# Layer norm and transposes of the second half of the tokens moved ahead of the attention units, with twelve of layer 0's weight tiles coded into buffers of their own

**Profiler page.** The page is one execution under the profiler, slowest core; times in us unless marked ns, Lnnn a source line. Parts: engine busy times, 40 slices in busy tenths (PEclk is TensorE's granted clock), DMA queues, the critical chain, the costliest instruction groups (busy, mean ns, idle before and its releaser), DMA issues.

```text
span 1723.8 us, 19272 instructions; the slowest of 8 cores (1706.6 to 1723.8 us)
## 1 busy us (share of the span) xinstructions
PE 1668.9 (97%) x7824; PEld 756.5 (44%) x7824; DVE 481.0 (28%) x636; ACT 355.6 (21%) x381; POOL 100.5 (6%) x86
## 2 busy tenths in 40 slices
PE   3998999999899999999999999999999999999998
PEld 2443444444344444444444444444444444444443
DVE  5129887899760000000000112330000000000010
ACT  2216675667300000000010001330000000000000
POOL 2001111111000000000011110000000000001010
PEclk9999788899999999999999999999999999999999
DMA  8904114111261111111122332240111111123241
GB/s 199 175 24 118 30 38 69 43 31 32 92 196 39 48 37 37 37 37 37 37 86 86 110 98 56 75 128 25 37 43 44 37 37 37 37 61 110 61 145 38
DMA packets 48662, 116.69 MB, mean 68 GB/s; under 512 B 5312, under 2 KB 21824, under 8 KB 48448
## 3 DMA queue, kind: packets, MB, share of 16 engines
q1 hardware_dynamic: 41376, 92.39, 18.0%
q0 software_dynamic: 4896, 14.69, 5.4%
q10 hardware_dynamic: 2304, 8.39, 1.5%
HBM read 113.36 MB, written 16.78 MB: 75 GB/s over the span
## 4 chain that ended last, share of the span: by engine, by line
PE 88%; DVE 6%; issue 3%; ACT 1%; DMA 1%; DVEq 0%; SPq 0%; ACTq 0%
PE ps L433 64%; PE ps L322 11%; PE ps L383 5%; PE ps L390 2%; PE ps L419 2%; DVE mem L688 2%; PE ps L340 2%; PE ps L348 2%; DVE w L648 1%; DVE wo_sb L708 1%; PE ps L311 0%; DVE n L675 0%; DVE bnd L683 0%; DVE stats_sb L604 0%; DMA xt<-x_tm 0%
## 5 line engine op out<-in xcount | busy, mean ns | idle before, releaser
L433 PE MATMUL ps<-h_sb,kr 128*128 128x512 f16 x5120 | 1105.4, 379 | 2.2 <-DVE po L744 2.2
L433 PEld LDWEIGHTS ps<-h_sb,kr 128*128 128x128 fp8e4 x5120 | 500.9, 98 | 606.5 <-issue 2.6
L448 ACT ACTIVATE h_sb<-ps,tcols_sb 128x1024 f16<-128x1024 f32 x128 | 142.5, 1113 | 1043.9 <-PE ps L433 825.1
L760 DVE TENSOR_SCALAR kr<-kr 128x1024 int32<-128x1024 int32 x80 | 61.3, 768 | 894.7 <-DMA kr<-k1t 692.3
L322 PE MATMUL ps<-xn_sb,w 128*128 128x512 f16 x1024 | 234.5, 390 | 8.8 <-ACT h_sb L448 7.1
L322 PEld LDWEIGHTS ps<-xn_sb,w 128*128 128x128 fp8e4 x1024 | 101.9, 100 | 137.5 <-issue 39.0
L383 PE MATMUL ps<-xn_sb,kq_sb 128*128 128x512 f16 x512 | 128.7, 410 | 1.3 <-issue 1.3
L825 POOL TENSOR_TENSOR accb<-accb,xr 128x1024 f32<-128x1024 f32 x16 | 37.6, 2348 | 1205.0 <-DMA xr<-x_fm 1205.0
L383 PEld LDWEIGHTS ps<-xn_sb,kq_sb 128*128 128x128 bf16 x512 | 52.6, 104 | 68.5 <-issue 38.6
L688 DVE TENSOR_TENSOR_SCAN mem<-mask_sb,bnd 128x1024 f32<-128x1024 bf16 x32 | 74.1, 2316 | 5.4 <-DVE bnd L683 5.2
L390 PE MATMUL ps<-xn_sb,wv 128*128 128x512 f16 x256 | 67.0, 410 | 0.0
(11 more groups left out here) (79 smaller groups left out, 517.2 us busy)
## 6 DMA issues: line engine op xcount, KB each, us to landing
kr<-k1t SPq DMA_DIRECT2D x64, 512.0 KB, 3.8
xt<-x_tm SPq DMA_DIRECT2D x16, 512.0 KB, 9.6
k0r<-k0t SPq DMA_DIRECT2D x64, 128.0 KB, 2.3
k0r<-k0b SPq DMA_DIRECT2D x64, 128.0 KB, 3.2
acc_d<-ob SPq DMA_DIRECT2D x8, 1024.0 KB, 5.1
kr<-k2t SPq DMA_DIRECT2D x16, 512.0 KB, 4.9
accb<-acc_d SPq DMA_DIRECT2D x16, 512.0 KB, 5.9
xr<-x_fm SPq DMA_DIRECT2D x16, 512.0 KB, 7.0
```

What stands on the lines that cost most here:

```text
L433: mm = e.matmul(ps[:, half * 512:half * 512 + 512], lhsT=w[:, kc, :], rhs=h[:, kc, half * 512:half * 512 + 512], start=(kc == 0), stop=(kc ...
L448: e.activation(out, bank(key), AF.Relu, scale=scale).then_inc(drained[U[key][1]], 1)
L760: e.tensor_scalar(w, w, 7, PM1, op0=ALU.logical_shift_left, op1=ALU.bitwise_xor).then_inc(r_kr, 1)
```

**Starting point.**

| what | value |
| --- | --- |
| time, three runs | 1718.35 us median (1713.88 to 1718.73) |
| profiled execution, its own time and its span | 1725.43 us, span 1723.8 us |
| spans of cores 0 and 1; granted clock | 1723.8 and 1723.5 us; 0.979 |
| spans of cores 2 to 7; granted clock | 1706.6 to 1712.3 us; 0.991 to 0.996 |
| granted clock of core 0, 120 to 170, 170 to 320, 320 to 370 us | 1.00, 0.79 to 0.81, 0.92 |
| granted clock of core 2, 120 to 170, 170 to 220, 220 to 320 us | 1.00, 0.90, 1.00 |
| TensorE busy of 50 us, 170 to 220 us, core 0 and core 2 | 44.75 and 41.36 us |
| TensorE busy of 50 us, 220 to 270 us, core 0 and core 2 | 50.00 and 47.43 us |
| busy over the span, core 0: TensorE, VectorE, ScalarE | 97%, 28%, 21% |
| one coding (`diff0`) on VectorE: at 124 us, and in the units | 0.42 + 0.42 + 0.29 us, and 0.42 + 1.30 + 0.29 us |
| one transposed token tile on TensorE in the units | 0.70 us |

**Task.**

```python
xn = _layernorm(x, axis=-1)
# attention: no scores, a running sum over chunks of 64 tokens
key, value, query = xn @ Wk + bk, xn @ Wv + bv, xn @ Wq + bq
key_phase = tanh(key @ Wkp + bkp) * phase_scale
query_phase = tanh(query @ Wqp + bqp) * phase_scale
mem_real = cumsum(value * cos(key_phase))        # within 64 tokens
mem_imag = cumsum(value * sin(key_phase))
retrieved = (mem_real * cos(query_phase) + mem_imag * sin(query_phase)) / sqrt(1024)
attn = xn + (layernorm(retrieved) * ln_g + ln_b) @ Wo + bo
# ffn: weights are booleans, read as +1 and -1
h = s0 * dense(k0, concat([xn, -xn]))            # 2048 -> 4096
h = s1 * dense(k1, relu(h) * 2)                  # 4096 -> 4096
ffn = s2 * dense(k2, relu(h) * 2)                # 4096 -> 1024
out = x + attn + ffn
```

**Change tried.** Token tiles 8 to 15 get their statistics between the evacuations of the two halves of the q fusion, and their norms and transposes between the second half and the bias product of q. Their loads wait for the bias product of k instead of that of q, and they land in 16 KB to 48 KB of the h1 buffer, where the k weights were. Twelve new buffers `w0k`, in memory that the first token tiles have left, take the coded layer 0 tiles 8 to 19; six of these are coded between the norms. A wait (`r_red`) is added in `turns`, and one (`r_xntm`) before the load of Wo goes.

```diff
-UNIT_XT = {7 + i: 8 + i for i in range(8)}
+NK = 20
 # bank_uses
+    for g in range(8, NG):
+        use(("xt", g), 4 + g % 4)
     use(("bias", "q"), 0)
     for u in range(NU):
-        if u in UNIT_XT:
-            use(("xt", UNIT_XT[u]), 4 + u % 2)
 # build
     xt = [sb(f"xt{g}", [128, 1024], F32, O_RET + 4096 * g if g < 7 else O_TMP + 26624 if g == 7
-             else O_H1 + 32768 + 4096 * (g - 8)) for g in range(NG)]
+             else O_H1 + 16384 + 4096 * (g - 8)) for g in range(NG)]
+    w0k = [sb(f"w0k_{i}", [128, 8, 128], FP8, O_RET + 16384 + 1024 * i) for i in range(NK - NS)]
+    def w0_of(n):
+        return w0k[n - NS] if NS <= n < NK else w0[n % 3]
 # pe_prog: layer0 reads w0_of(n)
+            if w == "q":                       # after its second half, before its bias product
+                for g in range(8, NG):
+                    transpose_x(g)
-            if u in UNIT_XT:
-                transpose_x(UNIT_XT[u])
 # act_prog
         for w in "kq":
             fuse_evac(w, 0)
+            if w == "q":
+                ln_rstd(2, 8, 16)
             fuse_evac(w, 1)
+        for g in range(8, NG):
+            xt_evac(g)
...
-            if u == 4:
-                ln_rstd(2, 8, 16)
-            if u + 1 in UNIT_XT:
-                xt_evac(UNIT_XT[u + 1])
 # dve_prog
             e.wait_ge(d_k0[n % 3], 32 * (n // 3 + 1))
-            if n >= 3:
-                full(e, ("l0", (n - 3) // 32, (n - 3) % 32))
-            w = w0[n % 3][:].rearrange("p k n -> p (k n)").bitcast(I32)
+            if NS <= n < NK:
+                e.wait_ge(r_xntm, 8)
+            elif n >= 3:
+                k = NS - 1 if NK <= n < NK + 3 else n - 3
+                full(e, ("l0", k // 32, k % 32))
+            w = w0_of(n)[:].rearrange("p k n -> p (k n)").bitcast(I32)
...
         for w in "kq":
             fuse_evac(w, 0)
+            if w == "q":
+                for g in range(8, NG):
+                    ln_stats(g)
             fuse_evac(w, 1)
+            if w == "q":
+                for g in range(8, 10):
+                    ln_norm(g)
+                for g in range(10, NG):
+                    ln_norm(g)
+                    diff0(g - 2)
             bias_add(w)
 # turns
+            if u:
+                e.wait_ge(r_red, u)
...
-        for n in range(NS, NS + 3):
-            diff0(n)
         turns(0)
         for u in range(NU):
-            if u < 4:
-                ln_stats(8 + 2 * u)
-                ln_stats(9 + 2 * u)
-            if 5 <= u < 13:
-                ln_norm(u + 3)
...
             memory(u)
-            if u in UNIT_L0 and UNIT_L0[u] + 3 < 32:
+            if NS + 6 + u < NK + 3:
+                diff0(NS + 6 + u)
+            if u in UNIT_L0 and NK + 3 <= UNIT_L0[u] + 3 < 32:
                 diff0(UNIT_L0[u] + 3)
 # pool_prog
             if u == 12:
-                e.wait_ge(r_xntm, 16)
 # sp_prog
-        full(e, ("bias", "q"))
+        full(e, ("bias", "k"))
         for g in range(8, NG):
             load_x(g)
```

More of the change, by code:

```diff
@@ L321, in layer0 @@
                 for kc in range(8):
-                    mm = e.matmul(ps[:, half * 512:half * 512 + 512], lhsT=w0[n % 3][:, kc, :],
+                    mm = e.matmul(ps[:, half * 512:half * 512 + 512], lhsT=w0_of(n)[:, kc, :],
                                   rhs=xn_t(kc, 2 * gr + half), start=(kc == 0), stop=(kc == 7))
```

**After the run.** Run time stayed within half a per cent, up by 0.30%.

The changed kernel took 1721.17 us (median of 20 runs) where the kernel before, run beside it, took 1716.53 us: ratio 1.0030, 95% interval 1.0021 to 1.0038. It is slower by about 4.6 us. In some runs of every kernel the cores of a die ran slower and the time was over 1.5% longer; the ratios leave these runs out.

A forecast was written before the change was run, and what follows sets the result against it. From 107 to about 255 us TensorE was taken to set the pace, fed by VectorE. Terms +15.5 - 8.6 - 5.5 = +1.4 us gave 1719.8 us, predicted as 1720 us, range 1708 to 1731.

The forecast's parts named there:

- the sum: Whole kernel: +15.5 us for the later first unit, -8.6 for two waits, -5.5 for eight transposes, together +1.4 us.
- within 0.3%: Whole kernel: the case that the time changes by no more than 0.3% either way, chance 0.41.
- slower: Whole kernel: the case that the time grows by over 0.3%, chance 0.30.
- a gain of a microsecond: Cores 2 to 7, at a higher clock, wait some 11 us in the units and come out about a microsecond ahead.
- The late start: Before the units: TensorE follows the norms' 2.0 us steps and starts the first unit at about 140.5 instead of 125.0: +15.5 us.
- The two waits: Inside the units: TensorE's waits of 5.59 us for layer 0's weights and 3.04 for a normed tile go: -8.6 us.
- the transposes: Inside the units: eight transposes of some 0.7 us each leave TensorE: about -5.5 us.
- should not hold TensorE again: First units: VectorE loses statistics, 1.7 us per token tile, and eight norms of 0.81 us, so it no longer delays TensorE.
- Cores 0 and 1 end last: Whole kernel: cores 0 and 1, at 0.81 of the clock for some 170 us, finish last and set 1719.8 us.
- A nearly idle TensorE comes back at a lower clock: After the thin stretch before the units: TensorE may return at a lower clock, against a faster result; no size given.
- the faster side: Thin stretch before the units: cores 0 and 1 escape part of their low clock, time about 1709 us; over 0.3% faster, chance 0.29.

**Why the prediction was right, and where its sum was wrong.**

The prediction gave 1720 us with 1708 to 1731 as the range, no clear change as the likeliest case, and +1.4 us as the sum. Measured were 1721.17 us and +4.6 us, a ratio of 1.0030 (1.0021 to 1.0038). The level and the range hold; the direction of the sum holds; its size is a third of what came. Part of the hit is luck. The forecast stood on 1718.35 us for the kernel before, which came out at 1716.53 beside the changed kernel, and the change was 3.2 us larger than forecast, so that two errors nearly cancelled in the 1720 us. The ratio of 1.0030 lies on the very bound between "within 0.3%", given 0.41, and "slower", given 0.30. And for the cores that ended last, those at full clock, the forecast had been a gain of a microsecond, where they lost 6.

**The main cause** is the order of the work inside the change, and not the moving ahead as such. Two places cost, and each was isolated by undoing it. With the six codings of layer 0 tiles taken out from between the norms and done behind the bias of q, the median span of cores with a mean clock of 0.984 or more fell from 1715.5 to 1708.5 us. With only the 2 MB load of Wo issued in unit 1 instead of unit 12, so that the value weights of unit 16 do not run behind it, it fell to 1712.2. With both, it fell to 1705.7, which is below the 1709.5 of the kernel before. With statistics, norms and transposes moved ahead but the coding part left out, it was 1709.8, level with the kernel before.

In VectorE's time this reads as follows. Nearly the same VectorE work is done, only earlier, and VectorE, which had next to no idle time within the units, loses more there than it gains ahead of them. On these cores the stretch from the bias of k to the last unit grew from 328.6 to 333.8 us, of which VectorE's work is 294.8 and 295.1. Its idle time ahead of the units fell by 9.4 us, as the statistics fill the gaps between evacuations; at the first tanh it rose by 6.0 (1.7 to 7.7 us), and later in the units by 8.3 (7.3 to 15.6 us), of which about 3 are a second wait for tanh in the first units; 5.8 went again with Wo's early load.

**The late start: +15.5 us forecast.** Right in mechanism: the norms took steps of 2.0 us because a coding of 1.27 us stood behind each, and TensorE could only follow. The first unit began 16.9 us later on core 6 (125.55 to 142.44) and 20.5 later on core 0, where 3 us had been lost earlier, at 30 to 60 us, at a lower clock (0.82). What is left above the forecast, 1.4 to 1.9 us, is the last transposed tile (1.01 us) and the 1.26 us between the bias product and the first unit, of which the sum had counted less than a microsecond together. The trace of before shows the second of them too, as 1.30 us.

**The two waits and the transposes: -8.6 and -5.5 us forecast.** These did come back to TensorE. On core 6 unit 16's k product began at 263.42 us in the changed kernel and at 265.30 before: the late start of 16.9 us was more than made good in sixteen units. Core 6 had more waits to lose than core 0, 13.7 us (5.6 for layer 0's weights and 8.1 for normed tiles). With them the sum in TensorE's time is +16.9 - 13.7 - 5.5 = -2.3 us, and -1.9 came. Up to this point the prediction's way of counting was right to half a microsecond.

**The step that failed** was to end the sum there, in TensorE's time. The prediction began by saying that TensorE sets the pace in this stage, and it concluded that VectorE, relieved of statistics and norms, "should not hold TensorE again". What TensorE made up, it could not keep. GpSimd issues the value weights in step with VectorE's units, and VectorE was still 5.3 us behind, so TensorE met an empty buffer in unit 16 and waited 4.8 us on core 6 and 7.2 on core 0. VectorE then waited for its tanh in turn. Undoing that by the early load of Wo gave 4.7 us of the stretch back, not the 8 to 10 us that TensorE's wait and its slow clock behind it would be worth. And with the coding part left out TensorE waited for the same weights, 5.3 to 7.7 us, but VectorE had no gap above 0.6 us behind it, and the kernel was level with the one before. The missing term of the sum was thus VectorE's own delay. A sign of it stood in the trace of before: on core 6 VectorE has no idle time above 0.9 us from 131 us to the end of the units, while TensorE waits 20 us in all for normed tiles, coded weights and evacuations. That VectorE alone sets the pace is not shown, though: with the codings behind the bias of q the gain was 7.0 us, where VectorE's idle time had promised 5.

**Cores 0 and 1 end last.** The sum was made for the slowest cores of one profile, at 0.81 of the clock for some 170 us, and the others were to come out 1 us ahead. Such a pair was in none of the 17 runs of the changed kernel that the ratio rests on. Cores at full clock set the time, and they came out 6 us behind (median 1709.5 to 1715.5 us). Taking such a pair as the usual end of the kernel hid the cores on which VectorE has next to no idle time. That no pair showed up after the change is not shown to be its doing: later, on another chip, 5 of 19 runs of the kernel before had one and 1 of 11 of the changed kernel.

**A nearly idle TensorE comes back at a lower clock.** Named as what stands against the faster side, and it came: between 127 and 150 us the granted clock of the cores was 0.50 to 0.65, and the first k and q products took 5.0 to 6.4 us instead of 3.6. With dummy products between the transposes the median core at full clock fell by 2.7 us, but the products ran at full rate on one core of eight only, so what the low clock cost stays open.

**What to carry to other kernels.**

Before moving work off a loop, find the engines that have next to no idle time in it, and sum the change for each of them, from a common point to the end of the loop. Where two are nearly without gaps, as VectorE and TensorE here, their idle times alone do not say which one limits; undoing one wait at a time does. Work moved ahead is only free if it fits in gaps that engine already has, and what stands directly before the loop delays its first result: put into the wait for that result what does not feed it, as the codings here. When one engine catches up and another does not, look at which loads are issued by the slower one: they become the next wait.

**What the runs showed of the hardware.**

TensorE's clock fell to half in the middle of the kernel from a single wait. Length of a stretch, busy time of GpSimd, granted clock, DMA share and GB/s, changed kernel, core 0:

```profile
265.00:270.00 5.00, 1.72 (x2) 1.00 1.00 159
270.00:275.00 5.00, 1.63 (x1) 0.76 0.86 126
275.00:280.00 5.00, 0.56 (x1) 0.50 0.19 36
280.00:285.00 5.00, 1.59 (x2) 0.71 0.39 52
```

The Trainium skill, "TensorE: Matmul & The Clock Gate", section "What's actually happening", gives 1.2 GHz for an idle and 2.4 GHz for a busy TensorE; by that rule, the trace agrees.

VectorE's reduction of the angle takes 1.28 us, and 2.10 where GpSimd's addition runs at the same time. Timeline of all engines, changed kernel, core 6:

```profile
239.69 1.63 POOL L832 TENSOR_TENSOR ret_sb<-mem 128x512 bf16<-128x512 f32 x1 [6.82 <-DVE mem L709]
...
240.31 2.10 DVE L695 SCALAR_TENSOR_TENSOR th<-th,cols_sb,n 128x1024 f32<-128x1024 f32 x1
```

In the stretch of 94 to 430 us on core 6 the change made this operation slower in all (45.2 to 47.6 us for 32), and these 2.4 us took back most of the 2.6 us that three more codings saved by running ahead of the units, at 0.42 us for their middle operation instead of 1.30. The Trainium skill, "SBUF — State Buffer", section "Who interferes with whom", says that a VectorE instruction with two SBUF inputs contends with a GpSimd instruction that reads SBUF; the trace agrees, with the 0.82 us above.

A pair of cores of one die ran at 0.81 of the clock for some 170 us in the profile of before, while the other pair of the same die had 0.95 to 0.97 over 170 to 320 us. How often some pair had a mean clock under 0.984 differed by chip, 30 of 30 runs of the kernel before on one and 5 of 19 on another; what sets it off was not found.
